# Reordering the store queue and the expert choice in a fused perceiver layer kernel

### Which function is being tuned?

```python
def layer(x, ctx):                      # x 128x32x256, ctx 128x257x256
    h = layernorm(x)
    q, k, v = heads(h @ wq), heads(ctx @ wk), heads(ctx @ wv)
    x = x + merge(softmax(q @ k.T + relative_bias) @ v) @ wo
    h = layernorm(layernorm_affine(layernorm(x)))
    keys, values = h @ Wk.T + bk, h @ Wv.T + bv
    w = exp((keys @ Wka.T + bka) / sqrt(256))
    w = w / cumsum(w, axis=1)
    x = x + cumsum(w * keys, axis=1) * values
    h = layernorm(x)
    logits = h @ gate_w                 # 8 experts
    mult, sel = sparse_mixer(logits)    # two experts, each gate from a masked softmax
    out = sum over the chosen e of gate_e * (silu(h @ w1[e]) * (h @ w3[e])) @ w2[e]
    return x + out
```

### Which lines change?

On SyncE the stores of a unit and the load of the next but one move from ahead of the statistics, the spread and the store of x2 to behind them. On VectorE `choose` moves from behind `low_k` and `invert_sums` to ahead of `gates`. On ScalarE `route_exp`, which needs what `choose` leaves, moves from the front of the step after it to the later part of the same step, ahead of `high_unit`. No instruction is added or taken away.

```diff
--- before.py
+++ after.py
@@ -392,16 +392,16 @@
             for n in range(STEPS):
                 if n + RING + 2 < B:
                     load_ctx(n + RING + 2)
-                for w in units_at(n - 1):
-                    store_unit(w)
-                    if w + 2 < UNITS:
-                        load_unit(w + 2)
                 for c in due(n, K_STAT):
                     store_stats(c)
                 for c in due(n, K_SPREAD):
                     spread_stats(c)
                 for c in due(n, K_BACK + 1):
                     store_x2(c)
+                for w in units_at(n - 1):
+                    store_unit(w)
+                    if w + 2 < UNITS:
+                        load_unit(w + 2)
             sp.wait_ge(s_padded, 16)
 
         def gpsimd(pool):
@@ -930,8 +930,6 @@
             for n in range(STEPS):
                 if n + 2 < B:
                     high_ctx(n + 2)
-                for c in due(n, K_GATES):
-                    route_exp(c)
                 for c in due(n, K_Z):
                     norm_z(c, 0)
                 for c in due(n, K_X3):
@@ -970,6 +968,8 @@
                         key_exp(c, half, banks(c, n))
                     for c in due(n, K_VALS + half):
                         keep_values(c, half, banks(c, n))
+                for c in due(n, K_CHOOSE):
+                    route_exp(c)
                 for w in units_at(n):
                     high_unit(w)
                 if n + 1 < B:
@@ -1248,6 +1248,8 @@
                 for half in range(CH):
                     for c in due(n, K_KW + half):
                         pool_keys(c, half)
+                for c in due(n, K_CHOOSE):
+                    choose(c)
                 for c in due(n, K_GATES):
                     gates(c)
                 for c in due(n, K_PLACE):
@@ -1256,8 +1258,6 @@
                     low_k(n + 1)
                 if n < B:
                     invert_sums(n)
-                for c in due(n, K_CHOOSE):
-                    choose(c)
                 for c in due(n, K_INV + 1):
                     invert_weights(c, 2, 3, False)
                 for c in due(n, K_BACK):
```

### What does the profiler show before the change?

How to read it: one execution, slowest core, us unless ns; L and a number is a source line. 1 busy time by engine, 2 the same in 40 slices (tenths; PEclk the granted TensorE clock), 3 DMA queues, 4 the chain that set the end, 5 groups by cost and what they waited for, 6 DMA issues and landing times.

```text
span 1776.4 us, 44771 instructions
## 1 busy us (share of the span) xinstructions
PE 1665.6 (94%) x12785; PEld 1466.3 (83%) x12786; DVE 1050.5 (59%) x3093; ACT 899.7 (51%) x2199; POOL 958.5 (54%) x1570
## 2 busy tenths in 40 slices
PE   5999999999989999999999767999999999999997
PEld 5988888888778788788887656888888888888886
DVE  4675685886876967967857665344333443343443
ACT  3776767677677677677665422222222222222222
POOL 4577678788787887887886542222222222222222
PEclk8999999999999999999999878999999999999999
DMA  4436435354265364363452245142334252433110
GB/s 134 136 114 168 126 112 157 115 159 157 88 170 159 98 169 147 95 195 115 139 163 93 96 175 200 43 145 79 108 112 148 75 180 82 143 114 104 41 39 11
DMA packets 129252, 217.95 MB, mean 123 GB/s; under 512 B 19353, under 2 KB 82383, under 8 KB 125009
## 3 DMA queue, kind: packets, MB, share of 16 engines
q1 hardware_dynamic: 114032, 139.77, 27.0%
q0 software_dynamic: 14496, 75.81, 12.1%
q10 hardware_dynamic: 576, 0.54, 0.1%
HBM read 664.24 MB, written 74.28 MB: 416 GB/s over the span
## 4 chain that ended last, share of the span: by engine, by line
PE 41%; POOL 24%; issue 9%; DMA 6%; DVE 3%; SPq 2%; POOLq 0%; ACT 0%; DVEq 0%; ACTq 0%
PE p L97 19%; PE py L97 10%; POOL ctxT_lo L412 4%; POOL unit_lo L480 3%; PE phT L1431 3%; POOL qbd_hi L422 3%; POOL xs_scratch L487 3%; POOL qbd_f L422 3%; POOL qbd_lo L429 2%; DMA stat_spread<-stat_scratch 2%; DMA out_x<-ysb,owner 2%; PE psc L603 2%; DMA ysb<-out_x,owner 1%; SPq L385 1%; PE pk L97 1%
## 5 line engine op out<-in xcount | busy, mean ns | idle before, releaser
L97 PE MATMUL p<-wbuf,xT_hi 128*128 x1136 | 366.7, 404 | 1.0 <-DVE xT_lo L1599 1.0
L825 ACT ACTIVATE pr<-scores_biased,nmax 128x257 f32<-128x257 f32 x512 | 254.8, 500 | 112.8 <-DVE nmax L1007 100.8
L97 PEld LDWEIGHTS p<-wbuf,xT_hi 128*128 128x128 f32 x1136 | 204.2, 189 | 38.8 <-issue 1.4
L412 POOL TENSOR_TENSOR ctxT_lo<-ctxT_all,ctxT_hi 128x512 fp32r<-128x512 f32 x128 | 165.8, 1295 | 127.2 <-ACT ctxT_hi L810 127.1
L1392 POOL DMA_INDIRECT ysb<-out_x,owner x71 | 72.9, 1026 | 298.5 <-issue 176.6
L97 PE MATMUL p<-wbuf,xT_lo 128*128 x568 | 223.2, 393 | 0.0
L1007 DVE CUSTOM_DVE_ANT_0 scores_biased<-psc,negbias_all 128x257 f32<-128x257 f32 x512 | 188.1, 422 | 49.0 <-PE psc L561 29.9
L97 PE MATMUL py<-wbuf,hT_hi 128*128 x1136 | 210.5, 283 | 5.1 <-DVE hT_lo L1603 5.1
L1616 DVE TENSOR_TENSOR h<-g,p 128x512 f32<-128x512 f32 x142 | 97.7, 688 | 192.9 <-PE p L97 192.6
L97 PEld LDWEIGHTS py<-wbuf,hT_hi 128*128 128x128 f32 x1136 | 185.4, 191 | 19.0 <-issue 8.8
L1502 ACT CAST hT_hi<-phT 128x512 fp32r<-128x512 f32 x142 | 83.3, 587 | 208.6 <-PE phT L1431 201.8
(11 more groups left out here) (246 smaller groups left out, 4196.8 us busy)
## 6 DMA issues: line engine op xcount, KB each, us to landing
wbuf<-split_weights POOLq DMA_DIRECT2D x71, 6144.0 KB
wbuf<-split_weights POOLq DMA_DIRECT2D x79, 1536.0 KB
ctxT_all<-in_ctxT SPq DMA_DIRECT2D x128, 256.0 KB, 2.8
unit_raw<-in_w SPq DMA_DIRECT2D x96, 256.0 KB, 3.4
split_weights<-unit_hi SPq DMA_DIRECT2D x96, 256.0 KB, 2.5
split_weights<-unit_lo SPq DMA_DIRECT2D x96, 256.0 KB, 2.9
xt<-xs_scratch SPq DMA_DIRECT2D x71, 132.5 KB, 2.4
stat_spread<-stat_scratch SPq DMA_DIRECT2D x56, 128.0 KB, 5.1
```

The source lines that it names most:

```text
L97: mm = pe.matmul(out, stationary[a], moving[b], start=(first and i == 0), stop=(last and i == len(EXACT) - 1))
L412: pool.tensor_tensor(ctxT[1][:, n % 2], raw[:, n % RING], ctxT[0][:, n % 2].bitcast(F32), ALU.subtract).then_inc(s_cl, 1)
L825: act.activation(pr[:, n % 2, g, :], sc[:, g, :], ACT.Exp, bias=nmax[:, n % 2, g:g + 1], scale=-1.0, accum_out=rsum[:, n % 2, g:g + 1]).th ...
```

### How long did it take before?

| | |
|---|---|
| time, median of 3 runs | 1778.07 us (1776.51 to 1782.13) |
| the profiled execution's own time | 1778.07 us |
| its span | 1776.4 us |
| mean granted TensorE clock | 0.971 of full speed |
| PE busy | 1665.6 us (94%) |
| DVE, POOL, ACT busy | 1050.5 us (59%), 958.5 us (54%), 899.7 us (51%) |
| chain that ended last, by engine | PE 41%, POOL 24%, issue 9%, DMA 6%, DVE 3%, SPq 2% |
| hardware queue of the loads and stores (q1) | 139.77 MB, 27.0% of 16 engines |

### What was predicted before the run?

The matmul engine, nearly always busy in the attention stage, was taken as the bound. About 1.7 us more idle per group, 12 to 14 us for 7 or 8 groups, other effects about nothing, gave 1790 us, range 1765 to 1803.

### Did it help?

Run time went up by 0.59%.

The changed kernel takes 1787.99 us (median of 14 runs, 1782.76 to 1795.93), the kernel before 1777.26 us (median of 14 runs): a ratio of 1.0059 with a 95% interval of 1.0042 to 1.0076, about 10.7 us slower.

The account below looks back on a forecast made before the run.

Parts of the forecast that it names:

- the term per group: Attention stage, matmul engine: about 1.7 us more idle time per group of 16 batches, 12 to 14 us over 7 or 8.
- The join gets its data sooner, and the wait for the masked queries goes: GpSimd's join, once per group: the earlier spread takes most of 4.67 us off it; PE's query waits total 20.4 us.
- The unit load lands about where the x2 store landed before, and ScalarE waits for it: SyncE's queue: the unit lands at about 275.6; ScalarE wants it at 269.91, ahead of two copies that weighing matmuls read.
- PE idles about 4.5 us in place of 2.64 us, a loss of 1.7 us in each of 7 or 8 groups, 12 to 14 us: Weighing matmuls: late ScalarE copies let PE resume only near 277, about 1.7 us more idle per group, 12 to 14 us.
- The clock's loss stays the same: Matmul engine: the clock's loss after an idle stretch was to stay about the same; no size in us given.
- The earlier choice of experts brings about nothing: VectorE and ScalarE: the choice moves within idle time, its exponential leaves the front of ScalarE's next step; about nothing either way.
- The other side: Unit loads still land when ScalarE needs them; the 20.4 us waiting mostly goes, about 1760 us; chance of faster 0.26.

### Why was the prediction right?

It was: 1790 us were forecast, in a range of 1765 to 1803, and 1787.99 us were measured, 0.59% above the time before. The mechanism of the slowdown was right; that the number is so close is in part luck, as the term per group was too large and what made up for it was not traced. The main cause is SyncE's new order of issue. It sends a group's spread statistics (eight transfers, 1 MB) and its x2 store (512 KB) ahead of the load of a weight unit. That load lands too late for ScalarE, which stands in program order in front of the unit, and so delays the copy of the probabilities that the matmul engine needs next. With SyncE's order changed alone the kernel took 1788.76 us, against 1775.36 us before, and PE waited 32.8 us for that copy; with the order of the changed kernel, but no unit issued right behind the spread, it took 1755.52 us.

- **The join gets its data sooner, and the wait for the masked queries goes.** Right in the outcome, by a path that was only half named. GpSimd's wait for the spread fell from 35.7 us in total to 10.5 us, and PE's wait for the masked queries (their low part, which GpSimd makes behind the join and the scores' matmuls read) from 20.4 us to 2.7 us. But the forecast had the spread overtake the unit of its own step. In the group that was read, the spread starts 4.86 us after the first store of the statistics in both kernels. What let it be issued sooner was that this small store, which the spread reads from, no longer stands behind the unit one step earlier, whose own stores wait for GpSimd: it goes out 0.67 us after the statistics are ready, for 3.34 us before.
- **The unit load lands about where the x2 store landed before, and ScalarE waits for it.** Right in kind, and somewhat too large. The estimate put ScalarE's resumption 5.2 us late; it waited 4.15 us in the group that was read, and 4.4 us in the mean of the seven groups. Its waits for units rose from 19.3 us in all to 36.0 us. This rests on the queue working off what was issued first: the load, issued at 266.07, was ready for the copy at 272.24. The Trainium skill, in "DMA: Bandwidth & Descriptors", section "Queues, rings and completion order", says that descriptors of a ring are taken up in ring order on each DMA engine, though they need not complete in that order. The traces fit this: behind the spread and the x2 store the unit load landed after 6.1 to 7.3 us in seven groups, where the median of all unit loads is 3.4 us.
- **PE idles about 4.5 us in place of 2.64 us, a loss of 1.7 us in each of 7 or 8 groups, 12 to 14 us.** Right in sign, too large in size. (4.5 less 2.64 is 1.9, and not 1.7, which would have made it 13 to 15 us.) In the seven groups PE waited 25.2 us for the copy, 3.6 us each, where it had waited 17.8 us for the queries, 2.5 us each: a loss of 1.05 us per group, 7.4 us in all. The new wait came short because the unit came sooner than estimated (ScalarE waited 4.4 us for 5.2). Over the whole run, with two further short waits for the copy, it is 26.7 us against 17.7 us saved. This net of 9.0 us is of the size of the 10.7 us between the medians and of the 7.1 us between the profiled spans; the rest of either was not traced.
- **The clock's loss stays the same.** Nearly, and not shown for every execution. From 270 to 286 us 0.89 was granted in both kernels, and over the profiled spans 0.971 before and 0.970 after; but over the 16 us behind the wait the next five groups show 0.80 to 0.89 after, for 0.79 to 1.00 before, and the mean of all executions is 0.969 after for 0.973. What this costs was not separated.
- **The earlier choice of experts brings about nothing.** Right in its sum: alone it measured a ratio of 0.9992 (0.9974 to 1.001). The reason given, that it moves within idle time, was incomplete. The choice on VectorE takes 2.7 us, and what stands behind it holds PE up by some 0.3 us in five of the groups: before, the copy of the probabilities, and now the low keys.
- **What would have made it faster.** The other side was that units still land in time, at about 1760 us. That state was built by shifting the units to steps away from the spread, and measured 1755.52 us. PE's wait for the queries was 14.6 us shorter than before, and PE was busy for 10.2 us less (1655.4 us for 1665.6) with the same matmuls, at a mean granted clock of 0.979 for 0.971; the two are more than the 19.7 us between the profiled spans, as other waits grew.

What the prediction didn't see is that the old schedule had two faults and the change mended one. With the units shifted and all orders as before, the kernel took 1770.38 us (1776.83 us before, measured beside it); with the new orders as well, 1755.52 us (1775.36 us before). So the order that costs 11 to 13 us where a unit follows the spread saves 13 to 15 us where none does. Part of this saving is that the small store of the statistics no longer waits behind a unit one step earlier: in one group it went out 3.6 us sooner than with the shift alone, and the spread with it.

Left open: with the x2 store put behind the unit, all else as changed, the kernel took 1773.85 us, some 14 us less than the changed one, of which PE's shorter wait (18.5 us for 26.7 us) accounts for 8.2 us. Whether the unit is late by the bytes ahead of it or by its late issue was not separated: without the x2 store ahead it was issued 1.00 us sooner and took 5.93 us for 6.17 us from there to its use.

### What carries over to other kernels?

When a transfer is moved to the front of a queue, price every transfer that it overtakes: take the landing time of the last one ahead, and ask which engine reads the overtaken data and what stands behind that read in program order. A wait on an engine off the critical path turns into a wait of the matmul engine when a copy that it needs is queued behind it. If two transfers are both wanted early, try giving one of them another step before trying their order. Here the step was worth 32 us under the new order and 6.5 us under the old one, and the order alone cost 13 us; the best time needed both. Look also one transfer further back: what the urgent transfer reads may itself be stuck in the queue.

### What did the runs show of the hardware?

Issuing itself took longer where much was under way. The load of a unit takes SyncE 0.44 to 0.45 us to issue in the median and took 0.77 us at 266.07, behind the spread and the x2 store, with the DMA engines busy throughout (a share of 1.06 from 264 to 272 us); the store ahead of it took 0.91 us. The longest issue of a unit load in the kernel before, at 42 us, took 5.86 us, also at a high share (0.97 from 42 to 48 us). So the transfers behind the spread were late twice, in their issue and in their landing (6.1 us for a median of 3.4).

The granted clock did not fall by the same amount after every wait of PE. Over the 16 us behind waits of 1.4 to 5.1 us it was between 0.79 and 1.00. With these waits gone from most groups it was 1.00 from 280 to 900 us, and PE was busy for 10.2 us less over the run with the same matmuls. So taking out short, regular waits may give back more than the waits themselves; that the clock follows from them is argued from this pair of kernels and was not tested alone.

Two changes of order that each show up as waits in the trace can cancel in the time: 0.30 us at the weighing for 0.31 us at the scores.
